# Half tiles of two experts in the second expert layer

**Profile.** The page is one execution under the profiler, slowest core; times in us unless marked ns, Lnnn a source line. Parts: engine busy times, 40 slices in busy tenths (PEclk is TensorE's granted clock), DMA queues, the critical chain, the costliest instruction groups (busy, mean ns, idle before and its releaser), DMA issues.

```text
span 985.2 us, 21580 instructions
## 1 busy us (share of the span) xinstructions
PE 846.0 (86%) x6248; PEld 728.8 (74%) x6248; DVE 559.3 (57%) x1924; ACT 393.2 (40%) x1374; POOL 409.7 (42%) x467
## 2 busy tenths in 40 slices
PE   5899999899999998899999999897999989998300
PEld 4688888689999996677767777677988878888300
DVE  3666666612121123588878787742766656665298
ACT  1222222321111114655656566503766656665200
POOL 3100000041111002146676666573777777777600
PEclk9799999889999997899999999998999999999755
DMA  8132232489999981993233322248888878888397
GB/s 267 38 112 99 88 112 86 153 295 339 326 330 321 328 279 51 289 318 108 103 114 112 107 104 103 106 144 293 267 273 259 265 245 257 266 255 259 128 421 315
DMA packets 125104, 205.31 MB, mean 208 GB/s; under 512 B 13392, under 2 KB 100688, under 8 KB 122960
## 3 DMA queue, kind: packets, MB, share of 16 engines
q1 hardware_dynamic: 100880, 143.31, 45.0%
q0 software_dynamic: 19712, 56.65, 15.7%
q10 hardware_dynamic: 4416, 4.20, 1.3%
HBM read 132.93 MB, written 71.17 MB: 207 GB/s over the span
## 4 chain that ended last, share of the span: by engine, by line
PE 45%; DVE 17%; DMA 12%; issue 10%; POOL 9%; ACT 5%; DVEq 1%; SPq 1%; POOLq 0%; ACTq 0%
PE PS L745 9%; POOL routed L1865 8%; DMA routed<-Q,idx_y 7%; PE PS L755 4%; DVE R L1731 4%; PE PS L613 4%; PE PS L631 3%; DMA R<-in_down 3%; PE PS L868 3%; PE PS L821 3%; ACT R L1169 2%; PE PS L998 2%; PE PS L991 2%; DVE R L1505 2%; PE PS L591 2%
## 5 line engine op out<-in xcount | busy, mean ns | idle before, releaser
L1865 POOL DMA_INDIRECT routed<-Q,idx_y x192 | 187.4, 976 | 72.6 <-issue 48.5
L1822 POOL DMA_INDIRECT queue<-Q,slot x128 | 125.9, 983 | 76.7 <-DVE nmax L1499 49.6
L1169 ACT ACTIVATE R<-PS,nmax 128x154 f32<-128x154 f32 x256 | 108.5, 547 | 63.6 <-DVE nmax L1499 63.6
L991 PEld LDWEIGHTS PS<-Q 128*128 128x128 f32 x768 | 115.4, 193 | 24.5 <-issue 7.7
L991 PE MATMUL PS<-Q 128*128 128x128 f32 x768 | 119.0, 278 | 9.6 <-issue 5.6
L998 PE MATMUL PS<-R,Q 128*128 x384 | 117.6, 388 | 9.3 <-DVE Q L1703 4.9
L745 PEld LDWEIGHTS PS<-R 128*128 128x128 f32 x992 | 115.2, 192 | 5.1 <-issue 3.3
L745 PE MATMUL PS<-R 128*128 128x128 f32 x992 | 116.2, 275 | 2.1 <-ACT R L1131 1.1
L1694 DVE COPY Q<-R 128x256 f32 x192 | 60.4, 315 | 51.6 <-PE PS L991 27.6
L1777 POOL TENSOR_TENSOR rstd<-var_eps,neg_half 128x1 f32<-128x1 f32 x32 | 17.8, 556 | 160.5 <-DVE var_eps L1329 160.3
L1234 ACT ACTIVATE Q<-PS 128x256 f32<-128x256 f32 x192 | 74.1, 386 | 24.0 <-PE PS L976 23.7
(11 more groups left out here) (271 smaller groups left out, 1602.4 us busy)
## 6 DMA issues: line engine op xcount, KB each, us to landing
Q<-queue SPq DMA_DIRECT2D x192, 192.0 KB
R<-in_gate_up SPq DMA_DIRECT2D x31, 1024.0 KB, 6.6
R<-routed SPq DMA_DIRECT2D x16, 1024.0 KB, 18.3
R<-in_down SPq DMA_DIRECT2D x31, 512.0 KB, 8.4
queue<-pads SPq DMA_DIRECT2D x16, 768.0 KB, 3.6
R<-in_W_up SPq DMA_DIRECT2D x16, 512.0 KB
R<-in_W_down SPq DMA_DIRECT2D x8, 1024.0 KB
routed<-R SPq DMA_DIRECT2D x31, 128.0 KB
```

The source lines that it names most:

```text
L991: i = pe.matmul(bank(2 + p)[:, 0:P], w_now[:, p, c, :], x1T[:, p, c, :], start=(c == 0), stop=(c == KC - 1))
L1169: i = act.activation(prob[:, g % 2].rearrange("p (k h) -> p h k", h=HG)[:, h, :], src, ACT.Exp, bias=nmax2[:, g % 2, h:h + 1], accum_out=d ...
L1822: pool.indirect_dma_start(out=queue1, out_offset=bass.IndirectOffsetOnAxis(ap=slot1[:, t * TOP1 + k:t * TOP1 + k + 1], axis=0), in_=pay[:, ...
L1865: pool.indirect_dma_start(out=routed1, out_offset=bass.IndirectOffsetOnAxis(ap=idx_y[:, a:a + 1], axis=0), in_=y1[:, k], in_offset=None).t ...
```

**Starting point.**

| what | value |
|---|---|
| median of three runs | 987.72 us |
| the profiled execution: time, span | 987.03 us, 985.2 us |
| busy over the span: PE, DVE, ACT, POOL | 846.0, 559.3, 393.2, 409.7 us |
| expert stage, 700 to 760 us (48 scatters), busy: PE | 55.90 us |
| the same stretch: DVE | 39.84 us |
| the same stretch: ACT | 39.19 us |
| the same stretch: POOL | 45.66 us |
| the same stretch: granted clock, DMA share, GB/s | 1.00, 0.84, 267 |
| first scatter of the stage, last one | 685.34 us, 930.06 us |

**Reference program.**

```python
def _L1_ffn_ref(x, centroids, expert_biases, Ws_up, Ws_down, W_up, W_down):
    ...
    xf = x.reshape(T, D)                       # T = 2048, D = 256
    shared = jax.nn.silu(xf @ Ws_up) @ Ws_down
    aff = xf @ centroids.T                     # E = 64 experts, F = 128
    _, idx = jax.lax.top_k(aff + expert_biases, 8)
    w = jax.nn.sigmoid(jnp.take_along_axis(aff, idx, axis=1))
    w = w / (jnp.sum(w, axis=-1, keepdims=True) + 1e-08)
    cw = jnp.zeros((T, E), dtype=x.dtype).at[jnp.arange(T)[:, None], idx].add(w)
    h = jax.nn.silu(jnp.einsum('td,edf->etf', xf, W_up))
    y = jnp.einsum('etf,efd->etd', h, W_down)
    routed = jnp.einsum('etd,te->td', y, cw)
    return (shared + routed).reshape(B, S, D)
```

**Change tried.** A tile of 128 rows now consists of two half tiles of 64 rows, each of any expert, so that an expert's rows are padded to 64; 160 tiles are walked. The first half's up and down weights are read where they lie, the second half's are copied by VectorE two tiles ahead into a ring of six. The up product now has the rows as the stationary operand and gives h with rows on partitions, which a new TensorE transpose turns and VectorE copies back. ScalarE does all the scaling. Padded rows carry a place out of bounds, which the scatter skips. Experts are read into registers for 8 tiles at a time, not 24.

```diff
-    NX1 = 192
+    H = P // 2
+    NX1 = 160
+    NH1 = 2 * NX1
-    HELD = 24
+    HELD = 8
+    LAG = 3
+    WNOW = LAG + 3
...
-                sp.dma_start(g1[:, k, :], queue1[bass.ds(at[k], P), :]).then_inc(S(f"x1_in{k}"), 16)
+                for a in range(2):
+                    sp.dma_start(g1[a * H:(a + 1) * H, k, :], queue1[bass.ds(at[2 * k + a], H), :]).then_inc(S(f"x1_in{k}"), 16)
...
-                for c in range(KC):
-                    i = pe.matmul(bank(2 + p)[:, 0:P], w_now[:, p, c, :], x1T[:, p, c, :], start=(c == 0), stop=(c == KC - 1))
+                for c in range(KC):
+                    pe.matmul(bank(2 + p)[0:H, 0:F1], x1T[:, p, c, 0:H], w_up1[:, bass.ts(e[2 * j], 1), c, :].rearrange("p o f -> p (o f)"),
+                              start=(c == 0), stop=(c == KC - 1), skip_group_check=True)
+                    i = pe.matmul(bank(2 + p)[H:P, 0:F1], x1T[:, p, c, H:P], w_now[:, j % WNOW, 0, c * F1:(c + 1) * F1],
+                                  start=(c == 0), stop=(c == KC - 1), skip_group_check=True)
...
+            def h1_T(j):
+                pe.wait_ge(S("h1"), nth("h1", j + 1))
+                if j >= 2:
+                    pe.wait_ge(S("h1T"), nth("h1T", j - 1))
+                pe.transpose(bank(4 + j % 2)[:, 0:P], h1[:, j % 4, :], ident[:, :]).then_inc(S("h1T_ps"), 1)
...
-                pe.matmul(bank(6 + j % 2)[:, 0:D], h1T[:, j % 4, :], w_dn1[:, bass.ts(e, 1), :], start=True, stop=True).then_inc(S("dn1_ps"), 1)
+                pe.matmul(bank(6 + j % 2)[0:H, 0:D], h1T[:, j % 4, 0:H], w_dn1[:, bass.ts(e[2 * j], 1), :], start=True, stop=True, skip_group_check=True)
+                i = pe.matmul(bank(6 + j % 2)[H:P, 0:D], h1T[:, j % 4, H:P], w_now[:, j % WNOW, 1, :], start=True, stop=True, skip_group_check=True)
+                i.then_inc(S("dn1_ps"), 1)
...
-                if j >= 2 and j % 2 == 0:
-                    out_x1(j - 2)
+                if j >= LAG:
+                    out_x1(j - LAG)
...
-                dve.tensor_scalar(idx_y[:, a:a + 1], g1[:, k, bass.ds(e + (D + E1), 1)].bitcast(I32), dump_at[:, k:k + 1], None, ALU.max).then_inc(S("idx_y"), 1)
-                dve.tensor_copy(w_col[:, a:a + 1], g1[:, k, bass.ds(e + D, 1)]).then_inc(S("w_col"), 1)
+                for h in range(2):
+                    own = slice(h * H, (h + 1) * H)
+                    both = g1[own, k, D:XW].rearrange("p (two e) -> p e two", two=2)[:, bass.ds(e[h], 1), :]
+                    dve.tensor_copy(gate_place[own, a, :], both.rearrange("p o two -> p (o two)")).then_inc(S("w_col"), 1)
+
+            def weights_b(j, e):
+                if j >= WNOW:
+                    dve.wait_ge(S("dn1_ps"), nth("dn1_ps", j - WNOW + 1))
+                pair = R[:, 0:NUP + E1 * D].rearrange("p (m e f) -> p e m f", m=2, e=E1)
+                dve.tensor_copy(w_now[:, j % WNOW], pair[:, bass.ts(e, 1)].rearrange("p o m f -> p (o m) f")).then_inc(S("w_now"), 1)
+
+            def h1_T(j):
+                dve.wait_ge(S("h1T_ps"), nth("h1T_ps", j + 1))
+                if j >= 4:
+                    dve.wait_ge(S("dn1_ps"), nth("dn1_ps", j - 3))
+                dve.tensor_copy(h1T[:, j % 4, :], bank(4 + j % 2)[:, 0:P]).then_inc(S("h1T"), 1)
...
-                pool.indirect_dma_start(out=routed1, out_offset=bass.IndirectOffsetOnAxis(ap=idx_y[:, a:a + 1], axis=0),
-                                        in_=y1[:, k], in_offset=None).then_inc(S(f"placed{k}"), 16)
+                pool.indirect_dma_start(out=routed1, out_offset=bass.IndirectOffsetOnAxis(ap=gate_place[:, a, 1:2].bitcast(I32), axis=0),
+                                        in_=y1[:, k], in_offset=None, bounds_check=FIRST + TOK * TOP1 - 1, oob_is_err=False).then_inc(S(f"placed{k}"), 16)
```

More of the change, by code:

```diff
@@ L53, in build @@
     COLS0 = 32
-    NX1 = 192
-    assert NX0 >= E0 - 1 + TOK // P and NX1 >= E1 - 1 + TOK * TOP1 // P
+    H = P // 2
+    NX1 = 160
+    NH1 = 2 * NX1
+    assert NX0 >= E0 - 1 + TOK // P and NH1 >= E1 - 1 + TOK * TOP1 // H
     RING = 8
@@ L63, in build @@
     SUMS = 8
-    QROWS = P + TOK
+    QROWS = H + TOK
     FAR = float(1 << 15)
-    DUMPS = RING * P
+    FIRST = TOP1
+    NOWHERE = 1 << 20
     AHEAD = 16
     KEEP = 46
-    HELD = 24
+    HELD = 8
+    LAG = 3
+    WNOW = LAG + 3
     queue1 = nc.dram_tensor("queue1", [E1 * QROWS, XW], F32).ap()
-    routed1 = nc.dram_tensor("routed1", [DUMPS + TOK * TOP1, D], F32).ap()
+    routed1 = nc.dram_tensor("routed1", [FIRST + TOK * TOP1, D], F32).ap()
     ctx = ExitStack()
@@ L128, in build @@
             LATER[f"placed{k}"] = (f"rows_in{k}", 16 * GROUPS0)
-        for name, before in (("x1T_ps", "x0T_ps"), ("x1T", "x0T"), ("up1_ps", "eg0_ps"), ("w_now", "sg0x"), ("h1T", "e0T"),
-                             ("dn1_ps", "dn0"), ("y1_1", "y0")):
+        for name, before in (("x1T_ps", "x0T_ps"), ("x1T", "x0T"), ("up1_ps", "eg0_ps"), ("w_now", "sg0x"), ("h1", "eu0_ps"), ("h1T", "e0T"),
+                             ("dn1_ps", "dn0"), ("y1", "y0")):
             LATER[name] = (before, NX0)
@@ L163, in build @@
         ones_row = sb("ones_row", [1, P])
-        iota16 = sb("iota16", [P, NX1], F16)
+        iota16 = sb("iota16", [P, NH1], F16)
         step128 = sb("step128", [P, NT])
+        step64 = sb("step64", [P, 2 * NT])
         token_id = sb("token_id", [P, NT])
@@ L185, in build @@
         tiles16 = sb("tiles16", [P, 1 + P], F16)
-        ended = sb("ended", [P, NX1], F16)
+        ended = sb("ended", [P, COLS0], F16)
         base = sb("base", [P, E0])
@@ L193, in build @@
         token_of = sb("token_of", [P, COLS0], I32)
-        expert_of = sb("expert_of", [1, NX1], I32)
+        expert_of = sb("expert_of", [1, NH1], I32)
         key_l = sb("key_l", [2, P], F16)
@@ L200, in build @@
         slot1 = sb("slot1", [P, NT * TOP1], I32)
-        pos1 = sb("pos1", [1, NX1])
         expert_rep = sb("expert_rep", [E1, P])
@@ L204, in build @@
         place0 = sb("place0", [P, NT])
[L205 to L208, removed]
+        gate_place = sb("gate_place", [P, AHEAD, 2])
         pads = sb("pads", [P, XW])
@@ L294, in build @@
         q = carver(Q)
-        g1, y1 = q(RING, XW), q(RING, D)
-        x1T, w_now, h1T = q(2, KC, P), q(2, KC, F1), q(4, P)
-        active1, began1, row_at = q(NX1), q(NX1), q(NX1)
+        g1 = q(RING, XW)
+        active1, began1, row_at, row_of = q(NH1), q(NH1), q(NH1), q(NH1).bitcast(I32)
+        y1, x1T, h1, h1T, w_now = q(RING, D), q(2, KC, P), q(4, F1), q(4, P), q(WNOW, 2, D)
         sums1 = R[:, 0:SUMS * TOP1 * D].rearrange("p (n k d) -> p n k d", n=SUMS, k=TOP1)
@@ L358, in _ @@
                 sp.dma_start(fmr[0:1, HD * h:HD * h + HD], fm_b.rearrange("(a e) -> a e", a=1)).then_inc(S("fm_in"), 16)
-            queue1_pads = queue1.rearrange("(e r) d -> r e d", e=E1)[0:P]
-            sp.wait_ge(S("pads_made"), 1)
+            queue1_pads = queue1.rearrange("(e r) d -> r e d", e=E1)[0:H]
+            sp.wait_ge(S("pads_made"), 2)
             for t in range(NT):
@@ L364, in _ @@
                 at = slice(t * E1 // NT, (t + 1) * E1 // NT)
-                sp.dma_start(queue1_pads[:, at], pads[:, :].unsqueeze(1).broadcast_to([P, E1 // NT, XW])).then_inc(S("pads_in"), 16)
+                sp.dma_start(queue1_pads[:, at], pads[0:H, :].unsqueeze(1).broadcast_to([H, E1 // NT, XW])).then_inc(S("pads_in"), 16)
             sp.wait_ge(S("expert_row"), 1)
@@ L422, in _ @@
                 if j % RING == 0:
-                    _, at = nc.values_load_multi_w_load_instructions(row_of[0:1, j:j + RING], engines=(sp.engine,), min_val=0, max_val=E1 * QROWS - P,
-                                                                     skip_runtime_bounds_check_because="the row names whole tiles of the regions alone")
+                    _, at = nc.values_load_multi_w_load_instructions(row_of[0:1, 2 * j:2 * (j + RING)], engines=(sp.engine,), min_val=0, max_val=E1 * QROWS - H,
+                                                                     skip_runtime_bounds_check_because="the row names whole half tiles of the regions alone")
                 k = j % RING
@@ L427, in _ @@
                     sp.wait_ge(S("x1T_ps"), nth("x1T_ps", j - RING + 1))
-                    sp.wait_ge(S("w_col"), nth("w_col", j - RING + 1))
-                sp.dma_start(g1[:, k, :], queue1[bass.ds(at[k], P), :]).then_inc(S(f"x1_in{k}"), 16)
+                    sp.wait_ge(S("w_col"), 2 * (j - RING + 1))
+                for a in range(2):
+                    sp.dma_start(g1[a * H:(a + 1) * H, k, :], queue1[bass.ds(at[2 * k + a], H), :]).then_inc(S(f"x1_in{k}"), 16)
             for k in range(RING):
@@ L436, in _ @@
                     sp.wait_ge(S("final"), t - SUMS + 1)
-                sp.dma_start(sums1[:, t % SUMS], routed1[DUMPS + t * P * TOP1:DUMPS + (t + 1) * P * TOP1, :].rearrange("(p k) d -> p k d", k=TOP1)).then_inc(S(f"sums_in{t % SUMS}"), 16)
```

(96 more changed lines are left out.)

15 lines of the change are left out of this document (1 added, 14 removed).

**Predicted.** The prediction took GpSimd's scatters, 1.28 us a tile, to set the expert stage's pace before, and expected 1.34 us after: 160 x 1.34 = 214 us, 32 us less, about 1 us given back, so 957 us, range 943 to 982.

**Effect.** The kernel now needs 2.6% more time.

The changed kernel takes 1013.86 us (median of eight runs, 1010.65 to 1017.21) against 988.16 us before: a ratio of 1.0262, 95% interval 1.0242 to 1.0282. It is slower, and the time lies outside the predicted range.

What follows compares the result with a forecast made beforehand.

Steps and rivals of the forecast that it cites:

- The saving of 32 scatters at 1.28 us, 41 us: Second layer's expert stage: 32 of 192 GpSimd scatters go, 32 x 1.28 = 41 us, if GpSimd stays slowest.
- the two halves on 64 columns run side by side: TensorE in the expert stage: each product done twice on 64 columns, the two halves overlapping in time.
- TensorE's tile as 1.10 us plus one transpose, 1.21 us: TensorE in the expert stage: a tile costs the earlier 1.10 us plus a transpose of 0.11, 1.21 us.
- the step from TensorE's 1.21 to 1.34 us: Expert stage: more frequent expert reads and half-partition instructions add to VectorE and TensorE, so a tile costs 1.34 us.
- ScalarE at 1.06 us: ScalarE in the expert stage: 0.82 us a tile plus half of 475 ns for taking every eviction, 1.06 us.
- VectorE at 1.15 us a tile: VectorE in the expert stage: 0.83 us, less 0.24 of eviction, doubled 315 ns copy, plus 0.25 for h: about 1.15 us.
- the copy of the transposed h: VectorE in the expert stage: a new copy each tile, estimated at 0.25 us.
- the larger copy of weights: VectorE in the expert stage: its copy of 315 ns a tile doubles.
- The slow case: Expert stage: VectorE or GpSimd's scatter needs 1.60 us a tile, 256 us, kernel 998 us; slower by over 0.3%: 0.09.
- The later start: Around the expert stage: longer pipeline fill and wider index arithmetic give about 1 us back.

**Why the prediction was wrong.**

The main cause is that the expert stage passed from GpSimd's pace to TensorE's, and the time of a tile grew more than the number of tiles fell: 160 tiles at 1.68 us are longer than 192 at 1.28 us, where the prediction had 1.34 us and a time of 957 us. The stage from first to last scatter went from 244.7 to 267.4 us, and its start moved back by 4.1 us.

- The saving of 32 scatters at 1.28 us, 41 us, was sized rightly, and the scatter with its bound stayed at 989 ns. But it is a saving only while GpSimd sets the pace. With 159 steps the old stage's 244.7 us would have been matched at 1.54 us a tile.
- That the two halves on 64 columns run side by side held: twin passes start 0.01 us apart, and the pairs of passes follow each other at 0.11 us.
- The step that failed first is TensorE's tile as 1.10 us plus one transpose, 1.21 us. It took 1.50 us between reads. The missing 0.29 us is where the array goes from 64-column products to 128-column transposes and back. With every product made once on all 128 columns and all else as in the changed kernel, the tile between reads took 1.20 us. With the tiles walked in pairs, so that two tiles share the two changes, and the weights copied early enough, the passes on 64 columns took 1.345 us a tile. The Trainium skill, "TensorEngine Tiling (Array Packing)", section Tiling Modes, says that going to another tiling mode, not just another tile, drains the engine; the trace agrees in that the gaps stand at the changes, and their size here is 0.29 us for going there and back.
- The reads of experts into registers stood in the prediction only within the step from TensorE's 1.21 to 1.34 us, 0.13 us for all the rest. Measured, the tile at every eighth place, where VectorE and TensorE read, took 2.80 us instead of 1.50, which is 0.16 us a tile alone. With TensorE's reads left out and nothing else changed the kernel took 1004.95 us instead of 1013.86.
- Missing altogether was SyncE. Two loads of 64 rows a tile, issued 0.65 to 0.70 us apart, and 16 addresses read for every eight tiles took SyncE 1.55 us a tile where hardly anything held it up, about the 1.54 us at which the stage breaks even. In the changed kernel TensorE hides this, though not by much: SyncE waited 11.7 us of the 200 from 700 to 900 us. With products on 128 columns and no reads by TensorE the kernel still took 994.40 us, at 1.555 us a tile; with one load of 128 rows in addition (and half the rows left out of the scatter) 965.88 us, at 1.41. So taking both extras off TensorE was not enough for a gain. The Trainium skill, "DMA: Bandwidth & Descriptors", section Rules for kernel authors, advises against two transfers to the two halves of the partitions, as both use the same 16 engines; here the price showed in SyncE's issuing, not in the engines, which were 60 to 64% busy from 700 to 900 us in the changed kernel.
- ScalarE at 1.06 us and VectorE at 1.15 us a tile were about right: from 700 to 760 us they were busy 39.97 and 38.73 us in some 36 tiles, 1.1 us each, and waited the rest. Of VectorE's terms the copy of the transposed h, put at 0.25 us without a row behind it, took 288 ns, and the larger copy of weights, put at twice 315 ns, took 457 ns. The slow case that the prediction named, 1.60 us a tile through VectorE or GpSimd, had nearly the right size on the wrong engines, which is luck.
- The later start was put at 1 us and measured 4.1 us. The wider index arithmetic is not behind it, as the first load of rows was issued at 676.10 us, against 676.74 before. The largest part, 2.7 us, lies between the first up product and the first down product, which took 6.3 us (681.17 to 687.43) against 3.6 us (680.40 to 683.95): one tile more lies between the two, and TensorE ran at the lower of its two clocks there (granted 0.50 from 679 to 686 us; before, from 679 to 683). How the rest divides was not tried.

The terms don't add up one by one. Leaving out TensorE's reads gave 9 us, products on 128 columns 16 us, both 19 us. As far as its waits show, SyncE's issuing caught them all: in the three it waited 0.3, 2.4 and 0.4 us from 700 to 900 us. What stays open is why SyncE took 1.61, 1.58 and 1.55 us a tile for the same loads, how much of the last gain to 965.88 us came from the rows left out of the scatter, and what held that kernel at 1.41 us a tile.

**What to carry to other kernels.**

When a slow stage is cut into fewer, fuller tiles, price every engine's tile again, the issuing queues and register reads too, and compare the largest with the break-even (old stage time by new number of tiles), not the old limit with itself. On TensorE keep work of one array width together: a change of width for every tile can eat what the packing saves. Behind one limit look at once for the next; here GpSimd's 1.28, SyncE's 1.55 and TensorE's 1.68 us a tile lay close together.

**What the runs showed of the hardware.**

- A change between 64-column and 128-column work on TensorE and back cost 0.29 us in the changed kernel, and was paid once for two tiles when they were walked in pairs (1.345 instead of 1.50 us a tile). With all work on 128 columns the tile took 1.20 us.
- A load of 64 rows took SyncE 0.65 to 0.70 us from issue to issue, one of 128 rows 0.53 us at the start of the stage before: half the rows were not half the issue.
- Reading 16 registers kept VectorE 1.22 us and TensorE 0.94 us (from one start to the next) from their work.
- A load whose source was 64 rows taken twice, with the two as the outer dimension, ran at 12.5% of the 16 DMA engines, and the kernel took 1438.96 us. The Trainium skill, "DMA: Bandwidth & Descriptors", section Rules for kernel authors, says that the slowest dimension bounds the number of engines and names such a broadcast; the share of 12.5% agrees with two engines.
